# Bias table written once, one-hots eight at a time, and a new order in the graph part of a fused graph-attention and T5 kernel

## The edit

The distance table is stored once (12 x 511), from a reversed form, and read with a step of one element per partition; `scores_max` reads the bias backwards. One operation makes eight one-hots (four source and four destination rows, interleaved in pairs), and the counting matmuls read every second element. The small loads change queue and order, 40 matmuls on zeros stand ahead of the first transposes, the counting is interleaved differently with the features of heads 0 and 1, `gpT` gets a second buffer, and the source row and the turned weights of the last head move.

```diff
-            gpT = gsb("gpT", [P, NB, N])
+            gpT = gsb("gpT", [P, 2, NB, N])
...
-            onehot = [t.bitcast(BF16)[:, 0:8 * N].rearrange("p (k e n) -> p k e n", k=4, e=2)
+            onehot = [t.bitcast(BF16)[:, 0:8 * N].rearrange("p (k n e) -> p k n e", k=4, e=2)
                       for t in (elu[:, 0].rearrange("p b c n -> p (b c n)"),
                                 elu[:, 1].rearrange("p b c n -> p (b c n)"),
                                 elu[:, 2].rearrange("p b c n -> p (b c n)"),
-                                h_nat[:, 1].rearrange("p b n -> p (b n)"))]
+                                x1[:, :, :].rearrange("p b n -> p (b n)"))]
...
-            idx_f = gsb("idx_f", [P, 2 * EC])
+            idx_b = gsb("idx_b", [P, EC, 2], BF16)
             iota = gsb("iota", [P, N])
-            iota_b = gsb("iota_b", [P, N], BF16)
+            iota_b = gsb("iota_b", [P, N, 2], BF16)
...
-        dist_dram = nc.dram_tensor("dist_dram", (P, H, REL), F32, kind="Internal").ap()
+        dist_dram = nc.dram_tensor("dist_dram", (H, REL), F32, kind="Internal").ap()
...
-            pool.dma_start(idx_i[:, 0, :], src.rearrange("(p c) -> p c", p=P)).then_inc(idx_loaded, 16)
-            pool.dma_start(idx_i[:, 1, :], dst.rearrange("(p c) -> p c", p=P)).then_inc(idx_loaded, 16)
-            pool.dma_start(iota[:, :], iota_in.partition_broadcast(P)).then_inc(idx_loaded, 16)
...
             power(1)
             head_vectors(0, avec[0])
+            pool.wait_ge(dist_ready, 1)
+            pool.dma_start(dist_dram, dist[:, :]).then_inc(dist_stored, 16)
             pool.wait_ge(alpha_ready, 1)
             head_vectors(1, avec[1])
-
-            pool.wait_ge(dist_ready, 1)
-            pool.dma_start(dist_dram.rearrange("p h r -> h p r"),
-                           dist[:, :].unsqueeze(1).to_broadcast([H, P, REL])).then_inc(dist_stored, 16)
             with pool.Fori(2, GH) as i:
...
-            skew = bass.AP(tensor=dist_dram.tensor, offset=dist_dram.offset + P - 1,
-                           ap=[[H * REL - 1, P], [REL, H], [1, BW]])
+            skew = bass.AP(tensor=dist_dram.tensor, offset=dist_dram.offset,
+                           ap=[[1, P], [REL, H], [1, BW]])
...
+            act.dma_start(idx_i[:, 0, :], src.rearrange("(p c) -> p c", p=P)).then_inc(idx_loaded, 16)
+            act.dma_start(idx_i[:, 1, :], dst.rearrange("(p c) -> p c", p=P)).then_inc(idx_loaded, 16)
+            act.dma_start(iota[:, :], iota_in.partition_broadcast(P)).then_inc(idx_loaded, 16)
+            for t, s_ in ((rel_sb, rel), (buckets, buckets_in)):
+                act.dma_start(t[:, :], s_).then_inc(rel_loaded, 16)
...
+            act_high(0, 0)
             split(0, 0, first=True)
-            act_high(0, 0)
             act_high(0, 1)
-            for r in range(1, RING):
-                split(0, r, first=True)
-            for g in range(4):
-                h_copy(0, g, 0, 0, 4 + g % 2)
+            act.wait_ge(dist_full, 1)
+            nc.scalar.activation(dist[:, :], bank[0][0:H, 0:REL], ACT.Copy).then_inc(dist_ready, 1)
+            split(0, 1, first=True)
+            h_copy(0, 0, 0, 0, 4)
+            split(0, 2, first=True)
+            for t, s_ in ((b1_sb, b1c), (ln1_sb, ln1c), (ln2_sb, ln2c)):
+                act.dma_start(t[:, :], s_).then_inc(small_loaded, 16)
+            act.dma_start(b2_sb[:, :], b2.partition_broadcast(P)).then_inc(small_loaded, 16)
+            act.dma_start(earlier[:, :, :], earlier_in.partition_broadcast(P)).then_inc(small_loaded, 16)
+            h_copy(0, 1, 0, 0, 5)
+            split(0, 3, first=True)
+            h_copy(0, 2, 0, 0, 4)
+            h_copy(0, 3, 0, 0, 5)
             row_spread(0)
+            split(1, 0)
+            h_copy(1, 0, 2, 1, 4)
+            split(1, 1)
+            h_copy(1, 1, 2, 1, 5)
             act.wait_ge(count_full, 1)
             for b in range(NB):
                 nc.scalar.activation(count[:, b, :], bank[2 + b][:, 0:N], ACT.Copy).then_inc(count_ready, 1)
-            act.wait_ge(dist_full, 1)
-            nc.scalar.activation(dist[:, :], bank[0][0:H, 0:REL], ACT.Copy).then_inc(dist_ready, 1)
-            h_copy(1, 0, 2, 1, 4)
+            act.wait_ge(small_loaded, 5 * 16)
             graph_exp(0)
-            h_copy(1, 1, 2, 1, 5)
-            split(1, 0)
             h_copy(1, 2, 2, 1, 4)
-            graph_pT(0)
+            graph_pT(0, 0)
             h_copy(1, 3, 2, 1, 5)
-            split(1, 1)
             with act.Fori(0, (GH - 2) // 2) as it:
...
-                    row_spread(i + 1)
-                    elu_all(i)
+                    elu_all(i, second=lambda: row_spread(i + 1))
...
-                    graph_pT(i + 1)
+                    graph_pT(i + 1, 1 - u)
             row_spread(GH - 1)
             graph_exp(GH - 1)
-            elu_all(GH - 2, LAST_BANKS, between=lambda: graph_pT(GH - 1))
+            elu_all(GH - 2, LAST_BANKS, between=lambda: graph_pT(GH - 1, 1))
...
+            def index_pairs():
+                dve.wait_ge(idx_loaded, 48)
+                nc.vector.tensor_copy(idx_b[:, :, :], idx_i[:, :, :].rearrange("p e c -> p c e"))
+                own.link(nc.vector.tensor_copy(iota_b[:, :, :], iota[:, :].unsqueeze(2).to_broadcast([P, N, 2])))
+
+            def one_hots(n):
+
+                if n >= 4:
+                    dve.wait_ge(onehot_used, n - 3)
+                nc.vector.tensor_tensor(onehot[n % 4], iota_b[:, :, :].unsqueeze(1).to_broadcast([P, 4, N, 2]),
+                                        idx_b[:, 4 * n:4 * n + 4, :].unsqueeze(2).to_broadcast([P, 4, N, 2]),
+                                        ALU.is_equal).then_inc(onehot_ready, 1)
+
+            layernorm(res, h_nat[:, 0], 1, nx_ready, index_pairs)
+            for n in range(3):
+                one_hots(n)
+            act_low(0, 0)
             split(0, 0)
-            act_low(0, 0)
             act_low(0, 1)
-            dve.wait_ge(idx_loaded, 48)
-            nc.vector.tensor_copy(idx_f[:, :], idx_i[:, :, :].rearrange("p a c -> p (a c)"))
-            own.link(nc.vector.tensor_copy(iota_b[:, :], iota[:, :]))
-
-            def one_hots(c, side):
-
-                for k in range(4):
-                    for end in range(2):
-                        col = c * 16 + (4 * side + k + EC * end)
-                        ins = nc.vector.tensor_scalar(onehot[side][:, k, end, :], iota_b[:, :],
-                                                      idx_f[:, bass.ds(col, 1)], None, ALU.is_equal)
-                ins.then_inc(onehot_ready, 1)
-
-            for c in range(EC // 16):
-                for side in range(4):
-                    if c:
-                        dve.wait_ge(onehot_used, c * 4 + (side - 3))
-                    one_hots(c, side)
-                if c + 1 < RING:
-                    split(c + 1, c + 1)
-            for half in range(2):
-                alphas(0, 0, half)
+            for n in range(3, 5):
+                one_hots(n)
+            split(1, 1)
+            for n in range(5, 8):
+                one_hots(n)
+            split(2, 2)
+            for n in range(8, 11):
+                one_hots(n)
+            alphas(0, 0, 0)
+            one_hots(11)
+            one_hots(12)
+            alphas(0, 0, 1)
+            one_hots(13)
+            split(3, 3)
+            one_hots(14)
+            one_hots(15)
+            graph_leaky(0)
             dve.wait_ge(count_ready, 2)
             own.link(nc.vector.tensor_scalar(mask[:, :, :], count[:, :, :], 0.0, MASKED, ALU.is_equal,
                                              ALU.mult))
-            graph_max(0)
+            graph_max(0, leaky=False)
             graph_norm(0)
+            alphas(1, 1, 0)
             split(4, 0)
-            alphas(1, 1, 0)
-            dve.wait_ge(small_loaded, 7 * 16)
+            alphas(1, 1, 1)
+            split(5, 1)
+            dve.wait_ge(small_loaded, 5 * 16)
             for b in range(NB):
                 ins = nc.vector.tensor_tensor(res[:, b, :], res[:, b, :], b2_sb[:, :], ALU.add)
             own.link(ins)
-            alphas(1, 1, 1)
-            split(5, 1)
             with own.loop(0, (GH - 2) // 2, 2 * (2 + 2 + 3)) as it:
...
-                        at = P * (NB - 1 - qb)
+                        at = BW - 1 - P * (NB - 1 - qb)
+                        back = slice(at, at - N if at >= N else None, -1)
                         ins = nc.vector.tensor_tensor_reduce(
                             out=prob[:, b, qb, :], in0=halves(SCORE_BANK + hd % 2)[:, qb, :],
-                            in1=bias[:, hd, at:at + N], scale=-1.0, scalar=BIG, op0=ALU.add, op1=ALU.min,
+                            in1=bias[:, hd, back], scale=-1.0, scalar=BIG, op0=ALU.add, op1=ALU.min,
...
+                    if p == 2 and between is not None:
+                        between()
...
-                                                    gpT[:, s, :], start=s == 0, stop=s == NB - 1)
```

(118 more changed lines are left out.)

## The program it belongs to

```python
def gat_layer(x, W, a_s, a_d, b, edge_index, concat):
    h = (x @ W).reshape(n, H, C)
    src, dst = (edge_index[0], edge_index[1])
    alpha_s = jnp.einsum('nhc,hc->nh', h, a_s)
    alpha_d = jnp.einsum('nhc,hc->nh', h, a_d)
    e = jax.nn.leaky_relu(alpha_s[src] + alpha_d[dst], NEG_SLOPE)
    m = jax.ops.segment_max(e, dst, num_segments=n)
    e = jnp.exp(e - m[dst])
    denom = jax.ops.segment_sum(e, dst, num_segments=n)
    alpha = e / (denom[dst] + EPS)
    msg = h[src] * alpha[:, :, None]
    out = jax.ops.segment_sum(msg, dst, num_segments=n)
    ...
    return out + b
...
# the T5 part, in each of 4 layers
bias = relative_position_bias(rel_emb, s)      # (12, 256, 256), depends on key - query only
scores = jnp.einsum('bqhd,bkhd->bhqk', q, k) + bias
attn = jax.nn.softmax(scores, axis=-1)
...
edge_index = jnp.stack([src, dst])
x = x + _L0_gnn_ref(_layernorm(x, axis=-1), ..., edge_index)
x = x + _L0_ffn_ref(_layernorm(x, axis=-1)[None], ...)[0]
```

## The kernel as it stood

| | before |
|---|---|
| time, median of 3 runs | 739.54 us (737.86 to 742.66) |
| the profiled execution | 737.69 us, span 736.0 us |
| busy: TensorE / VectorE / ScalarE | 673.6 / 507.4 / 396.9 us (92% / 69% / 54%) |
| DMA issue to landing: `dist_dram<-dist` / `av<-in_avec`, median | 47.4 us (3,066 KB) / 4.5 us (768 KB) |
| DMA issue to landing: `bias<-dist_dram` | 10.0 us (2,304 KB), issued at 327.9 us |
| first use of `bias` (L923, 96 operations, median 420 ns) | 344.3 us |
| TensorE busy in 20-30, 30-40, 40-50 us | 9.28, 8.09, 7.92 us |
| TensorE busy in 16-20 us, granted clock | 3.56 us, 0.57 |
| TensorE busy in 124-260 us | 136.00 us of 136 |
| TensorE busy in 260-280 us | 17.05 us of 20 |

### Profiler output for the unedited kernel

One profiled execution on the slowest core, in us unless ns is written; L12 is line 12 of the kernel. 1 busy time (PEld: TensorE's weight loads), 2 busy tenths in 40 slices (PEclk: granted clock), 3 DMA queues, 4 the chain that ended last, 5 costly groups with the idle time before them and its releaser, 6 DMA issues.

```text
span 736.0 us, 12525 instructions
## 1 busy us (share of the span) xinstructions
PE 673.6 (92%) x4348; PEld 616.6 (84%) x4348; DVE 507.4 (69%) x1300; ACT 396.9 (54%) x715; POOL 18.0 (2%) x32
## 2 busy tenths in 40 slices
PE   2889976999999998989999899999899998999995
PEld 2768965999999997979888798889898888888894
DVE  4998717957769586568772797638497637865485
ACT  3205624464745646427654575656666536756563
POOL 2001000000000000010000000000000000000000
PEclk9999997999999999999999999999999999999998
DMA  9437874537344372207233164303552312552031
GB/s 326 189 129 121 171 224 171 198 122 280 112 188 167 141 287 97 100 16 283 88 132 119 65 211 136 123 17 130 197 197 95 129 65 86 190 194 81 9 121 43
DMA packets 15993, 105.78 MB, mean 144 GB/s; under 512 B 2460, under 2 KB 2620, under 8 KB 6464
## 3 DMA queue, kind: packets, MB, share of 16 engines
q1 hardware_dynamic: 12400, 91.35, 34.2%
q0 software_dynamic: 2720, 13.17, 7.4%
q10 hardware_dynamic: 816, 0.55, 0.2%
HBM read 101.13 MB, written 3.93 MB: 143 GB/s over the span
## 4 chain that ended last, share of the span: by engine, by line
issue 64%; PE 18%; DVE 8%; DMA 6%; ACT 2%; POOL 1%; SPq 0%; DVEq 0%; POOLq 0%; ACTq 0%
DMA av<-in_avec 5%; PE bank L1143 5%; PE bank L1144 5%; PE bank L1145 5%; PE bank L1235 3%; DVE elu L845 3%; DVE w_lo L688 2%; DMA raw<-in_slabs 1%; DVE h_nat L845 1%; ACT w_hi L395 1%; DVE prod L745 1%; POOL rs_out L348 1%; ACT elu L446 0%; DVE act_lo L712 0%; DVE v_nat L1133 0%
## 5 line engine op out<-in xcount | busy, mean ns | idle before, releaser
L395 ACT ACTIVATE w_hi<-raw 128x2304 fp32r<-128x2304 f32 (+2 forms) x82 | 161.7, 1990 | 30.0 <-DMA raw<-in_slabs 16.9
L688 DVE TENSOR_TENSOR w_lo<-raw,w_hi 128x2304 fp32r<-128x2304 f32 (+3 forms) x61 | 142.2, 2333 | 24.2 <-ACT w_hi L395 23.5
L1143 PE MATMUL bank<-act_hi,w_hi 128*128 128x256 f32 (+2 forms) x384 | 114.5, 298 | 7.2 <-DVE act_lo L714 5.0
L1143 PE MATMUL bank<-w_hi,hid_hi 128*128 128x384 f32 (+1 forms) x328 | 112.8, 344 | 2.8 <-DVE hid_lo L1105 2.3
L1143 PE MATMUL bank<-w_hi,act_hi 128*128 128x384 f32 x312 | 109.3, 350 | 5.0 <-DVE act_lo L712 3.9
L1145 PE MATMUL bank<-w_hi,hid_lo 128*128 128x384 f32 (+1 forms) x328 | 110.0, 335 | 0.0
L1144 PE MATMUL bank<-w_lo,hid_hi 128*128 128x384 f32 (+1 forms) x328 | 109.8, 335 | 0.0
L1144 PE MATMUL bank<-act_lo,w_hi 128*128 128x256 f32 (+2 forms) x384 | 108.3, 282 | 0.0
L1145 PE MATMUL bank<-act_hi,w_lo 128*128 128x256 f32 (+2 forms) x384 | 108.2, 282 | 0.0
L1144 PE MATMUL bank<-w_lo,act_hi 128*128 128x384 f32 x312 | 105.4, 338 | 0.0
L1145 PE MATMUL bank<-w_hi,act_lo 128*128 128x384 f32 x312 | 105.3, 338 | 0.0
(11 more groups left out here) (147 smaller groups left out, 949.6 us busy)
## 6 DMA issues: line engine op xcount, KB each, us to landing
raw<-in_slabs SPq DMA_DIRECT2D x74, 1152.0 KB, 5.1
av<-in_avec POOLq DMA_DIRECT2D x8, 768.0 KB, 4.5
dist_dram<-dist POOLq DMA_DIRECT2D x1, 3066.0 KB, 47.4
bias<-dist_dram POOLq DMA_DIRECT2D x1, 2304.0 KB, 10.0
raw<-in_slabs SPq DMA_DIRECT2D x6, 288.0 KB, 2.9
res<-in_x SPq DMA_DIRECT2D x2, 384.0 KB, 3.7
av<-in_a POOLq DMA_DIRECT2D x1, 768.0 KB, 4.6
out<-v_nat SPq DMA_DIRECT2D x2, 384.0 KB, 2.3
```

The lines of the kernel that those rows point to most:

```text
L395: nc.scalar.activation(w_hi[0:rows, r, 0:n], raw[0:rows, r, 0:n], ACT.Copy)\
L688: nc.vector.tensor_tensor(w_lo[0:rows, r, 0:n], raw[0:rows, r, 0:n], w_hi[0:rows, r, 0:n].bitcast(F32), ALU.subtract)\
L1143: nc.tensor.matmul(to, a_hi, b_hi, start=start, stop=False)
```

## Forecast, written ahead of the run

TensorE bounds the head loop except where the table store starves it, and VectorE the counting stage; 15 + 5 + 1.5 - 2, about 20 us saved, gives 719 us, range 711 to 729.

## Measured

New time over old: 0.9705, so faster.

The kernel after takes 717.83 us (median of 4 runs, 716.37 to 719.98), the kernel before 739.40 (4 runs of the same comparison, 737.86 to 742.66): a ratio of 0.9705, 95% interval 0.9664 to 0.9746, so 21.6 us or 2.9% less. The span of the profiled execution is 714.7 us, for 736.0 before.

What follows compares the result with a forecast made beforehand.

Steps and rivals of the forecast that it cites:

- the main cause: Head loop: the 3 MB distance-table store delays head vectors queued behind it; writing it once takes back 14 to 16 us.
- the counting term: Counting stage, bound by VectorE: 16 one-hot operations replace 128, gaining about 5 us, with 2 us set against it.
- the moved row of the last head: Last heads: the later row saves 1 to 2 of TensorE's 2.95 us idle in 260 to 280.
- the 17 us that the forecast counted as lost to the store: Head loop: TensorE idle 2.8, 10.8 and 1.1 us between 66 and 124, plus about 2.5 at clock 0.60.
- the forecast's way to a slower kernel: Attention stage: backwards bias reads double 96 operations of 420 ns; with unpaired one-hots about 745 us; over 1% slower, chance 0.03.
- a warm clock: Counting stage: TensorE's idle time and the cold clock at 16 to 20 us, together worth about 5 us.

## Afterwards

### Why the prediction was right

The measured time was 717.83 us, the forecast 719 with 711 to 729. The direction, the range and the main cause hold; but the counting term was far too small, the moved row of the last head gained nothing, and a loss in the T5 layers was not foreseen. That the sum came out near is in part luck.

**The main cause: a 3 MB store ahead of small loads in one queue.** The forecast took back 14 to 16 us for writing the distance table once. With that part alone the kernel before went from 740.24 to 724.84 us, 15.4 us, and its loop over heads shortened by 14.9 us. The chain was read rightly: store, head vectors of head 2 behind it (36.99 us), VectorE's dot products, the row that ScalarE spreads, and only then the aggregation. Of the 17 us that the forecast counted as lost to the store, the 2.8 us of idle time between 66 and 98 us are not the store's: with the table stored once TensorE is busy 29.13 of these 32 us, for 29.18 before. The cost is the order in the queue: the store was issued at 57 us and landed at about 105, and the vector behind it, issued at 71.9, landed at 108.9. With all 3,066 KB still written, but from ScalarE's queue, the kernel took 722.95 us and the slowest vector landed after 17.2 us for 37.0, though the DMA engines were 0.81 to 0.96 busy from 80 to 110 us. (ScalarE's queue is a hardware queue and GpSimd's a software queue in the profile; whether a second software queue does as well no run shows.)

**The counting stage: forecast 5 us less 2, measured more.** The forecast took 16 operations of an estimated 1.1 us for 128 of 0.2, and 1.16 us came. What failed is the rest of the term: "Against that I set 2 us for strided one-hots as matmul operands and for the later first split." The strided reads cost nothing (276 ns for 274 in a matmul, 96 for 98 in a weight load; 24 matmuls in a row took 2.89 us for 2.99), and the first split came 1.3 us later, but in that time TensorE had done three groups of counting and the table's product, some 4 us of work that used to stand between later features. The first aggregation came 10.6 us earlier, not 3. Of that, eight at a time alone gave 4.9 us in the old order (6.6 us in the kernel's time, 733.61 for 740.24), and 3.2 in the new one; the new order with the old operation gave 7.4.

**The last head's row: forecast 1 to 2 us, nothing came.** The forecast wanted it out of TensorE's 2.95 us of idle time near the last heads. That idle time is 3.2 us after: a wait of 1.4 us for the turned weights went, and one of 1.8 us for the source row came. From head 5's aggregation to the last one it was 46.45 us before and 45.15 after, but that is TensorE's clock (granted 0.96 before, 1.00 after), and a kernel without the moved row (table once and eight at a time alone) had 45.0 at 1.00. Why the clock was higher is not shown.

**The loss that was not foreseen: 2.7 us in the T5 layers.** Nothing there changed but the direction of the bias read, and that, the forecast's way to a slower kernel, cost nothing: 96 operations of 419 ns for 420. The place is the turn of the loop over T5 layers, where TensorE pauses twice although its operands are there: 1.6 and 1.1 us before, 1.5 and 2.2 after. So 1.0 us of the loss is longer pauses, and 1.7 is TensorE at a granted clock of 0.52 and 0.62 in the 4 us behind them, where it was 1.00 before. Without the 40 matmuls on zeros that the change puts at the start, the second pause and the low clock were gone and the kernel took 713.20 us. That it is the fetching of instructions is argued, not shown. For it speaks that these matmuls move where TensorE's later instructions lie, and that ScalarE, whose program this leaves unchanged, kept its own pause of 5.6 us. But with the one-hots made one at a time in the order of after, where TensorE and ScalarE run as many instructions as in after and only VectorE's program is longer, TensorE's pauses were 3.0 and 2.3 us and ScalarE's 7.8, so an engine's own program is not all that sets them. By the Trainium skill, Runtime: NRT & Kernel Launch, section "Instruction fetch mechanics", a taken branch to a place outside the window of instructions that the engine holds makes it fetch them first; the runs agree in that the pauses stand at the loop's turn, and do not show what sets their length.

**The sum came out near because errors cancel.** By the traces the 21.3 us are 10.6 (counting) plus 12.9 (the loop over heads, 14.9 less 2.0 given back at its start) plus 0.5 (from there to the first use of the bias), less 2.7 in the T5 layers. The counting came out 7.6 us above its term; the loop over heads, the last head and the T5 layers came out 2.1, 1.0 and 2.7 below theirs. Two of the change's parts, table once and eight at a time, gave 21.7 us by themselves (717.47 for 739.20); the new order, the 40 matmuls, the other queues, the second buffer and the moved row together gave nothing net that the runs can tell. That hides a gain and a loss: without the 40 matmuls the same change took 713.20 us, 4.3 less than those two parts alone (both timed beside 739.20). So the matmuls that the forecast counted on for a warm clock cost what the rest had gained: the granted clock at 16 to 20 us is 1.00 without them too.

### What to carry to other kernels

Look for a large transfer in the queue of small loads that someone waits for: give it another queue, or make it small; here the DMA engines were as busy in the kernel that waited as in the one that did not. When an engine waits for its first operands, put independent work there; but matmuls that only keep the clock up need a reason, since the real work may do that already, and here they cost more at the turn of a loop some 500 us later than they gained. Split a gain by marks in the traces, not by times alone: with its one-hots made one at a time the kernel after took 6.9 us more (724.70), of which the place of the one-hots showed 3.2.

### What the runs showed of the hardware that had not been expected

- A pause in which an engine waits for nothing stands at the turn of a long loop: TensorE 1.4 to 1.7 us and another 1.0 to 1.4 in the five kernels (the one before among them) with the old order of TensorE's work, 1.5 and 2.2 in after, 3.0 and 2.3 with the one-hots made one at a time in the order of after, 1.5 alone without the 40 matmuls. ScalarE's at that place was 3.2 to 3.5 us in those five, 5.6 in after with and without the 40 matmuls, and 7.8 with the one-hots made one at a time.
- TensorE reads bf16 operands with a step of two elements at the same rate, as weights and as moving data (96 and 276 ns, for 98 and 274).
- VectorE reads single-precision data backwards at the same rate (419 ns for 420 over 256 values).
- 128 partitions that read overlapping pieces of a 24 KB table (2,304 KB in all) took 9.9 us, as from 128 copies (10.0 us).
- The 12 x 511 values written 128 times went at 3,066 KB in 47.4 us, 65 KB per us, in the GpSimd queue, beside the loads of the weight slabs.
